# Latent attention: softmax sums by one GpSimd add per exponential tile and sixteen sums over keys on TensorE

## What was changed

Each exponential tile holds two neighbouring tiles of 128 keys for two heads. GpSimd now adds these two into one of four `two_keys` homes, one add per tile, for all queries; VectorE has no adds left. `add_keys` is called for every two exponential tiles (all four heads, 256 keys), 16 times instead of 4, and accumulates in PSUM. It runs one pair of tiles behind `weigh_values`, in the same batches. ScalarE's slot, VectorE's division and the load of the down weights wait on the new counters. The `stop` flag of the values' matmuls moves to the last sum of a quad.

```diff
-        key_sums = [[latent.home[:, at:at + 2 * OWN]... for at in (2 * b * 2 * OWN, second)] ...]
+        two_keys = [latent.home[:, at:at + 2 * OWN].rearrange("p (e q) -> p e q", e=2)
+                    for at in (0, 2 * OWN, 4 * OWN, latent.FREE)]
...
@@ SyncE, ahead of the down weights' load
+            sp.wait_ge(quarter_done, SHARES)
-            sp.wait_ge(total_done, QUADS)
+            sp.wait_ge(total_done, 4 * QUADS)
...
@@ GpSimd
             for j in range(B_TILES):
                 pool.wait_ge(exp_done, j + 1)
-                if two == 0:
-                    if quad >= 2:
-                        pool.wait_ge(total_done, quad - 1)
-                    pool.tensor_tensor(total, half[0], half[1], ALU.add).then_inc(pool_added, 1)
-                else:
-                    pool.wait_ge(pool_added, adds_before(j - 1))
-                    pool.tensor_tensor(total, total, half[0], ALU.add).then_inc(pool_added, 1)
-                    pool.wait_ge(pool_added, adds_before(j) + 1)
-                    pool.tensor_tensor(total, total, half[1], ALU.add).then_inc(pool_added, 1)
+                if j >= 4:
+                    pool.wait_ge(total_done, j // 2 - 1)
+                probs_of = probs[j % SLOTS]
+                pool.tensor_tensor(two_keys[j % 4], probs_of[:, :, 0:OWN], probs_of[:, :, OWN:2 * OWN],
+                                   ALU.add).then_inc(keys_added, 1)
...
@@ ScalarE, ahead of exponential i
-                    act.wait_ge(pool_added, adds_before(i - SLOTS + 1))
-                    if shared_before(i - SLOTS + 1):
-                        act.wait_ge(dve_added, shared_before(i - SLOTS + 1))
+                    act.wait_ge(keys_added, i - SLOTS + 1)
...
@@ VectorE: add_exponentials and all its calls go; divide waits on the new count
-                dve.wait_ge(total_done, quad + 1)
+                dve.wait_ge(total_done, 4 * quad + 4)
...
@@ TensorE
-                                     start=tile == 0, stop=tile == TILES - 1, tile_position=(0, h * HEAD_DIM1))
+                                     start=tile == 0, stop=False, tile_position=(0, h * HEAD_DIM1))
...
-            def add_keys(quad):
-                pe.wait_ge(pool_added, adds_before(8 * quad + 8))
-                if shared_before(8 * quad + 8):
-                    pe.wait_ge(dve_added, shared_before(8 * quad + 8))
+            def add_keys(j):
+                quad, two = divmod(j, 4)
+                pe.wait_ge(keys_added, 2 * j + 2)
                 for h in range(QUAD):
                     last = pe.matmul(sums[quad % 2][h * HEAD_DIM1:(h + 1) * HEAD_DIM1, OWN:2 * OWN], ones[:],
-                                     key_sums[quad % 2][h // 2][:, h % 2, :], start=True, stop=True,
-                                     tile_position=(0, h * HEAD_DIM1))
+                                     two_keys[(2 * j + h // 2) % 4][:, h % 2, :],
+                                     start=False, stop=two == 3, tile_position=(0, h * HEAD_DIM1))
...
                     for behind in range(behind, i - 1):
+                        if behind % 2 == 0 and behind:
+                            add_keys(behind // 2 - 1)
                         weigh_values(behind // 2, behind % 2)
                     behind = i - 1
-                if kind == "b" and i >= 11 and i % 8 == 3:
-                    add_keys(i // 8 - 1)
             for behind in range(behind, B_TILES):
+                if behind % 2 == 0:
+                    add_keys(behind // 2 - 1)
                 weigh_values(behind // 2, behind % 2)
-            add_keys(QUADS - 1)
+            add_keys(B_TILES // 2 - 1)
```

More of the change, by code:

```diff
@@ L2024, in latent_attention @@
         own_tables = sparse.first[:, 2 * SEQ:2 * (SEQ + OWN)].rearrange("p (x t) -> p x t", x=2)
-        key_sums = [[latent.home[:, at:at + 2 * OWN].rearrange("p (e q) -> p e q", e=2) for at in (2 * b * 2 * OWN, second)]
-                    for b, second in ((0, 2 * OWN), (1, latent.FREE))]
+        two_keys = [latent.home[:, at:at + 2 * OWN].rearrange("p (e q) -> p e q", e=2)
+                    for at in (0, 2 * OWN, 4 * OWN, latent.FREE)]
         values = s.sb("values", [P, TILES, DIM])
@@ L2059, in latent_attention @@
         b_done, exp_done, pv_done = s.sem("b_done"), s.sem("exp_done"), s.sem("pv_done")
-        pool_added, dve_added, total_done = s.sem("pool_added"), s.sem("dve_added"), s.sem("total_done")
+        keys_added, total_done = s.sem("keys_added"), s.sem("total_done")
         out_done, joined = s.sem("out_done"), s.sem("joined")
@@ L2069, in latent_attention @@
         LEAD = 12
-        SHARED = 2
         wd, wv, wu = (slice(q * DIM, (q + 1) * DIM) for q in range(3))
@@ L2098, in latent_attention @@
         PLACE = {tile: n for n, tile in enumerate(ORDER1)}
[L2100 to L2115, removed]
         def ring_of(kind, i):
@@ L2233, in _ @@
             for j in range(B_TILES):
-                quad, pair, two = b_tile(j)
-                total, half = key_sums_at(j, 0)
                 pool.wait_ge(exp_done, j + 1)
-                if two == 0:
-                    if quad >= 2:
-                        pool.wait_ge(total_done, quad - 1)
-                    pool.tensor_tensor(total, half[0], half[1], ALU.add).then_inc(pool_added, 1)
-                else:
-                    pool.wait_ge(pool_added, adds_before(j - 1))
-                    pool.tensor_tensor(total, total, half[0], ALU.add).then_inc(pool_added, 1)
-                    pool.wait_ge(pool_added, adds_before(j) + 1)
-                    pool.tensor_tensor(total, total, half[1], ALU.add).then_inc(pool_added, 1)
+                if j >= 4:
[3 more added lines that the diff above has]
+                                   ALU.add).then_inc(keys_added, 1)
             inverse_deviation(pool, own_norm, slice(0, OWN_TILES), 0)
@@ L2376, in pick_latents @@
                                                  in1=own_lat[:], op0=ALU.mult, op1=ALU.add).then_inc(picked, 1)
[L2378 to L2394, removed]
             def multiply(n):
@@ L2476, in _ @@
                     join_top(quad)
-                if i > LEAD:
-                    add_exponentials(i - LEAD - 1)
                 if i == 25:
@@ L2482, in _ @@
                     low_output(0)
-            add_exponentials(19)
             divide(1)
-            for j in range(20, 23):
-                add_exponentials(j)
             low_output(1)
-            add_exponentials(23)
             dve.wait_ge(o_hi_done, 1)
             dve.tensor_tensor(wo_lo, latent.out, wo_hi.bitcast(F32), ALU.subtract).then_inc(o_lo_done, 1)
-            for j in range(24, 28):
-                add_exponentials(j)
             sparse.low_weights(dve, 0, 0)
-            add_exponentials(28)
             divide(2)
-            for j in range(29, 32):
-                add_exponentials(j)
             low_output(2)
@@ L2600, in weigh_values @@
                     pe.wait_ge(val_copied, TILES)
+                    pe.wait_ge(ones_done, 1)
                 if two == 0 and x == 0 and quad >= 2:
@@ L2609, in weigh_values @@
                                      probs[(2 * j + h // 2) % SLOTS][:, h % 2, x * OWN:(x + 1) * OWN],
-                                     start=tile == 0, stop=tile == TILES - 1, tile_position=(0, h * HEAD_DIM1))
+                                     start=tile == 0, stop=False, tile_position=(0, h * HEAD_DIM1))
                 last.then_inc(pv_done, 1)
-            def add_keys(quad):
-                if quad == 0:
-                    pe.wait_ge(ones_done, 1)
-                pe.wait_ge(pool_added, adds_before(8 * quad + 8))
-                if shared_before(8 * quad + 8):
-                    pe.wait_ge(dve_added, shared_before(8 * quad + 8))
+            def add_keys(j):
+                quad, two = divmod(j, 4)
+                pe.wait_ge(keys_added, 2 * j + 2)
                 for h in range(QUAD):
                     last = pe.matmul(sums[quad % 2][h * HEAD_DIM1:(h + 1) * HEAD_DIM1, OWN:2 * OWN], ones[:],
-                                     key_sums[quad % 2][h // 2][:, h % 2, :], start=True, stop=True,
-                                     tile_position=(0, h * HEAD_DIM1))
+                                     two_keys[(2 * j + h // 2) % 4][:, h % 2, :],
+                                     start=False, stop=two == 3, tile_position=(0, h * HEAD_DIM1))
                 last.then_inc(total_done, 1)
```

## The program it belongs to

```python
# 16 heads; q, k of 16 columns each, v of 32
attn = jnp.einsum('bqhd,bkhd->bhqk', q, k) * scale
attn = jax.nn.softmax(attn, axis=-1)          # exp(...) / sum over keys
out = jnp.einsum("bhqk,bkhd->bqhd", attn, v)
out = out.reshape(b, s, d) @ wo
```

## The kernel as it stood

| what | value |
|---|---|
| median of 2 runs | 1138.08 us |
| the profiled execution's own time | 1135.27 us |
| its span on the slowest core | 1133.5 us |
| busy PE, DVE, ACT, POOL | 952.1, 746.5, 341.5, 224.9 us |
| exponentials of latent attention | 32, from 961.0 to 1023.5 us of the span |
| first and last add for the softmax sums on POOL | 962.1 and 1030.1 us |
| output of latent attention added to the stream (first DVE add) | 1040.9 us |

### One profiled run, no edit

How to read it: one execution, slowest core, us unless ns; L and a number is a source line. 1 busy time by engine, 2 the same in 40 slices (tenths; PEclk the granted TensorE clock), 3 DMA queues, 4 the chain that set the end, 5 groups by cost and what they waited for, 6 DMA issues and landing times. The chain is left out here.

```text
span 1133.5 us, 12908 instructions; the slowest of 8 cores (1124.0 to 1133.5 us)
## 1 busy us (share of the span) xinstructions
PE 952.1 (84%) x4860; PEld 779.5 (69%) x4860; DVE 746.5 (66%) x1177; ACT 341.5 (30%) x539; POOL 224.9 (20%) x337
## 2 busy tenths in 40 slices
PE   4996638867866999999999999999999735775996
PEld 4884436756755888888888888888888523333994
DVE  5687885777567676665667666656644726777686
ACT  2565323331312222222122222221222213562441
POOL 0001587864002000000000000000000112973131
PEclk9997859998957999999999999999999755777898
DMA  5136322120307301122111111110000486202410
GB/s 150 53 115 180 68 60 49 40 61 14 89 19 173 95 21 56 56 56 57 56 48 36 29 56 56 56 56 1 1 1 1 80 172 152 76 1 93 169 38 19
DMA packets 52006, 73.91 MB, mean 65 GB/s; under 512 B 21800, under 2 KB 36936, under 8 KB 50280
## 3 DMA queue, kind: packets, MB, share of 16 engines
q1 hardware_dynamic: 51656, 72.56, 24.3%
q10 hardware_dynamic: 288, 0.52, 0.1%
HBM read 61.52 MB, written 10.22 MB: 63 GB/s over the span
## 5 line engine op out<-in xcount | busy, mean ns | idle before, releaser
L301 DVE TENSOR_TENSOR fp_hidden<-fp_gelu,fp_up 128x512 f32<-128x512 f32 x64 | 43.8, 686 | 127.7 <-PE fp_up L76 127.7
L121 POOL TENSOR_TENSOR k_rstd<-k_var,k_power 128x4 f32<-128x4 f32 x4 | 4.0, 1008 | 578.5 <-DVE k_var L115 578.5
L274 DVE TENSOR_TENSOR k_stream<-k_stream,fp_down 128x512 f32<-128x512 f32 x128 | 87.6, 686 | 43.4 <-PE fp_down L76 41.7
L348 ACT ACTIVATE fp_gelu<-fp_gate 128x512 f32<-128x512 f32 x64 | 38.1, 597 | 256.9 <-PE fp_gate L76 256.9
L74 PE MATMUL fp_gate<-fp_feat_hi,fp_w_hi 128*128 128x512 f32 x256 | 101.5, 396 | 6.0 <-POOL fp_w_lo L223 3.0
L76 PE MATMUL fp_gate<-fp_feat_hi,fp_w_lo 128*128 128x512 f32 x256 | 101.2, 395 | 0.0
L75 PE MATMUL fp_gate<-fp_feat_lo,fp_w_hi 128*128 128x512 f32 x256 | 101.1, 395 | 0.0
L74 PE MATMUL fp_up<-fp_feat_hi,fp_w_hi 128*128 128x512 f32 x256 | 99.7, 390 | 0.0
L75 PE MATMUL fp_up<-fp_feat_lo,fp_w_hi 128*128 128x512 f32 x256 | 99.6, 389 | 0.0
L76 PE MATMUL fp_up<-fp_feat_hi,fp_w_lo 128*128 128x512 f32 x256 | 99.6, 389 | 0.0
L74 PE MATMUL fp_down<-fp_w_hi,fp_h_hi 128*128 128x512 f32 x256 | 99.6, 389 | 0.0
(11 more groups left out here) (363 smaller groups left out, 2184.2 us busy)
## 6 DMA issues: line engine op xcount, KB each, us to landing
f_early<-codes SPq DMA_DIRECT2D x8, 768.0 KB
f_early<-scales SPq DMA_DIRECT2D x8, 768.0 KB
fp_words<-codes SPq DMA_DIRECT2D x8, 768.0 KB
fp_scale<-scales SPq DMA_DIRECT2D x8, 768.0 KB
la_first<-w_sparse SPq DMA_DIRECT2D x4, 1024.0 KB, 7.7
k_stream<-w_sparse SPq DMA_DIRECT2D x4, 1024.0 KB, 7.8
k_home<-w_sparse SPq DMA_DIRECT2D x4, 1024.0 KB, 5.8
f_early<-qkv SPq DMA_DIRECT2D x6, 576.0 KB, 8.1
```

What stands on the lines that cost most here:

```text
L274: dve.tensor_tensor(tile, tile, down_ps[j][:], ALU.add).then_inc(added, 1)
L301: dve.tensor_tensor(hidden[:, c, :], gelu[:, c, :], up_ps[c][:], ALU.mult).then_inc(product_done, 1)
L348: act.activation(gelu[:, c, :], gate_ps[c][:], ACT.Gelu_apprx_tanh).then_inc(gelu_done, 1)
```

## Measured

Run time stayed within half a per cent, down by 0.46%.

The kernel takes 1133.17 us (median of 14 runs), the kernel before 1137.29 us (median of 13 runs in the same sessions). The ratio is 0.9954, with a 95% interval of 0.9934 to 0.9973: 5.2 us faster (3 to 8). Four of the 14 runs of the changed kernel fell in a slower state of the chip, with a lower granted clock on one half of its cores (1205.57 to 1223.42 us); the ratio leaves such runs out and the plain medians do not, so the ratio is the figure to use. The profiled execution took 1131.99 us, with a span of 1130.2 us on its slowest core (core 4; before it was core 3).

A forecast was written before the change was run, and what follows sets the result against it. The prediction took the loop over exponential tiles in latent attention to bound the kernel. Its terms, +3.5 for added matmul groups, -3 and -5.5 for two waits, summed to -5 us: 1133 us, range 1128 to 1139.

The forecast's parts named there:

- The added groups of matmuls lengthen the loop by 3.5 us: Exponential loop, TensorE: about six of 12 added groups hold back the next scores, +3.7 to +6.5 us, counted as +3.5.
- Freeing GpSimd in the first half buys nothing: Loop's first half: GpSimd is busy 17.53 of 18 us, but waits run between TensorE's scores and VectorE's maxima; no gain by itself.
- ScalarE's wait of 3.14 us for VectorE's division goes, -3 us: Loop's second half: ScalarE waits for an att tile because VectorE's division stands behind its own adds; removing them gives -3 us.
- The wait of 7.86 us ahead of the last sum goes, of which 5.5 us is kept: After the last values: TensorE no longer waits for VectorE's last add; -5.5 us kept after GpSimd's last add and lag.
- the allowance for GpSimd's lag: At the last sum: GpSimd's last add (1.26 us) and its lag behind nine exponentials leave 5.5 of 7.86 us gained.
- The output projection starts earlier by as much, and is otherwise unchanged: Behind the last sum over keys: the projection starts earlier by the 5.5 us kept, and the rest shifts unchanged.
- GpSimd's adds at 40 us where 67 had been spent: Exponential tiles: one 1.26 us GpSimd add per tile, 40 us in all where 67 us were spent.
- its way to the other side: Strongest slower case: low-clock groups all exposed +6.5, batches waiting for GpSimd +3, waits only -8: 1140 us; no separate chance given.

## Review

### Why the prediction was right, and where its terms were not

The prediction gave 1133 us, 5 us less than before; the kernel took 1133.17 us, and the ratio to the kernel before, 0.9954 (0.9934 to 0.9973), is 5.2 us (3 to 8). The cause was right and the size of the sum came out, but that it came out so closely is luck: of its terms one all but failed and one was too large, and two effects that it did not have made up for most of that. The main cause of the measured outcome is that VectorE no longer adds exponentials. With these adds alone left out of the kernel before, it took 1125.66 us, ratio 0.9895 or 12 us less; with them put back into the changed kernel, beside GpSimd's full adds, it took 1142.99 us, ratio 1.0044 or 10 us more than the changed one. About half of the 12 us is given back: by the groups of ones matmuls that TensorE now has in the loop (six of the twelve added), and by GpSimd, which alone must now keep up with the exponentials and falls behind.

Step by step, with the stage cut into its pieces (means of eight cores; "loop" is from the first exponential to the last maximum over keys, "tail" from there to the last exponential):

- **The added groups of matmuls lengthen the loop by 3.5 us.** Right in size. The loop as a whole went from 41.8 to 44.1 us, 2.2 by the unrounded means. With 4 groups instead of 16 in the changed kernel it was 40.2 us, and 43.6 and 44.0 in two kernels with all 16 at the same granted clock (0.84; one halves GpSimd's last 16 adds, one puts VectorE's adds back): 3.4 to 3.8 us. About 0.9 of that is the joining of the maxima, told next, and not the groups' own time.
- **Freeing GpSimd in the first half buys nothing.** Probably too strong. The loop with 4 groups and the light GpSimd (40.2 us) is 1.6 us shorter than before at the same clock (41.8); the eight loops of either kernel lie over 4 us apart, so the difference is about twice its own standard error (0.8 us, an estimate from that scatter). Most of it can be read: the joining of the maxima, an operation of VectorE on 128x8 elements in the chain that leads to the next quad's exponentials. On the slowest core it took 1.29 and 0.93 us beside GpSimd's adds, and 0.17 in the changed kernel with GpSimd idle at that moment. VectorE's timeline, of the kernel before (first fence) and of the changed one (second):

```profile
968.60 1.29 DVE L2426 TENSOR_TENSOR att_top<-att_half_top 128x8 f32<-128x8 f32 x1
...
985.57 0.93 DVE L2426 TENSOR_TENSOR att_top<-att_half_top 128x8 f32<-128x8 f32 x1
```

```profile
968.74 0.17 DVE L2382 TENSOR_TENSOR att_top<-att_half_top 128x8 f32<-128x8 f32 x1
...
987.25 0.17 DVE L2382 TENSOR_TENSOR att_top<-att_half_top 128x8 f32<-128x8 f32 x1
```

  Summed over its three times in the loop and averaged over the cores it was 2.0 us before, 1.2 in the changed kernel (on five of the eight cores one of the three still falls beside an add, 0.76 to 1.29 us) and 0.5 with 4 groups. The 1.5 us between 2.0 and 0.5 are nearly the 1.6; the joining was not changed by itself, so that it is the cause is read and not shown.
- **ScalarE's wait of 3.14 us for VectorE's division goes, -3 us.** This is the step that failed. The wait went (0.26 is left), but the stretch from the last maximum to the last exponential went from 18.7 to 18.4 us, not to 15.7. It came back as a new wait: TensorE, before it weighs the next tiles, waits 2.18 us for a GpSimd add (1.8 to 3.2 on the eight cores), cannot start the next score tiles, and ScalarE stands idle for 2.27 (2.3 to 4.0). The prediction charged GpSimd's lag only to the end of the stage. The lag has two parts in the trace of the slowest core: four adds took 9.3 us beside VectorE's two wide subtractions where four take 4.96 in the loop, and GpSimd had stood idle for 3.50 us ahead of them until TensorE freed a home. On three cores without that second part TensorE still waited 1.8 to 1.9 us; kernels with more homes, or with the subtractions elsewhere, were not tried. With GpSimd's last 16 adds at half size and every instruction in its place, that stretch was 15.1 us on every core and the kernel 4.6 us faster than the changed one; with the adds full and TensorE waiting for them only at a quad's end it was 14.7.
- **The wait of 7.86 us ahead of the last sum goes, of which 5.5 us is kept.** Right in mechanism, and a little too large: from the last exponential to the last sum over keys it is 4.7 us where 9.1 stood, so 4.4. With the halved adds it is 2.3, so the allowance for GpSimd's lag was the right kind of term.
- **The output projection starts earlier by as much, and is otherwise unchanged.** A term was missed: from the last sum to the first add of the output it took 5.4 us instead of 6.9. Before, TensorE came to it after 7.86 idle microseconds; its matmuls start 0.43 us apart at first, at the low level of the clock (1.2 of 2.4 GHz), and 0.23 apart later, 0.66 of full speed in the mean. Now it comes after 0.86, and they start 0.26 apart throughout, at 0.81. All eight cores began the projection at the low level before, none does in the changed kernel; on six of them the matmuls are 0.23 apart from the start. The windows of the kernel before (first fence) and of the changed one (second), columns as busy time by engine, clock, DMA share and GB/s:

```profile
1033.40:1040.90 7.50, 7.50 (x26) 5.93 (x23) 4.81 (x5) 0.41 (x1) 0.00 (x0) 0.66 0.77 281
```

```profile
1029.40:1035.30 5.90, 5.90 (x26) 4.92 (x23) 4.83 (x5) 0.41 (x1) 0.00 (x0) 0.81 0.67 210
```

So the sum was +3.5, -3, -5.5, which is -5, and measured +2.2, -0.3, -4.4, -1.4, which is -3.9 us in the stage of the profiled executions and -5.2 (3 to 8) in the timed ones. The prediction was too hopeful by 2.7 us in the tail and by 1.1 behind it; against that stood 1.3 us in the loop and 1.4 in the projection that it did not see. That they nearly cancel is luck. The 1.3 us between the stage's -3.9 and the timed -5.2 lie within the interval and are not explained.

Two figures of the prediction do not hold by themselves. It put GpSimd's adds at 40 us where 67 had been spent: they took 44.2 and 58.7. And its way to the other side let the lag eat most of the last wait and still booked -8 us; with most of 7.86 gone some 7 at most is left of the two waits together. That way, 1140 us with every batch waiting for GpSimd, was the right mechanism at a smaller size: one wait of 1.8 to 3.2 us in mid-tail and shorter ones at the end, rather than one per batch.

### What to carry to other kernels

- When work moves from a shared engine to one engine, the wait that ends there is only half the question: the engine that is left must keep the pace of what feeds it, and a matmul batch that waits for it in order stops the score tiles behind it as well. Here that returned most of a 3 us gain, and a version in which GpSimd has half the work in the last two quads was 4.6 us faster still (it leaves sums out, so it shows what the lag costs and is not a way to get it back).
- Two engines that split one elementwise job do not get two engines' speed when their operations stretch each other. Here a 128x320 add of VectorE took 0.48 us with GpSimd idle and 1.39 to 1.44 beside its 128x512 adds. Read the same operation with and without the other engine busy before a split is priced.

### What the runs showed of the hardware

- VectorE and GpSimd operations with two inputs in SBUF lengthen each other, wide ones up to threefold and a tiny one eightfold. A 128x2048 subtraction on VectorE took 3.35 us beside GpSimd's 128x512 adds and 2.28 alone; such an add took 3.32 us beside it and 1.27 alone; a 128x320 add on VectorE took 1.39 to 1.44 against 0.48; an operation on 128x8 elements took up to 1.4 against 0.17. The Trainium skill, SBUF — State Buffer, "SBUF: two separate sides" and "Who interferes with whom", says that such an instruction of VectorE reads its second input through the port pair shared with GpSimd, that this pair is an exclusive lock, and that whoever starts first has it for the whole instruction while the other blocks. The traces agree: the excess of VectorE's wide subtraction (3.35 - 2.28 = 1.07 us) is less than one GpSimd add, and that of the GpSimd add (3.32 - 1.27 = 2.05) less than one subtraction. The maxima, which read PSUM alone, kept their 1.22 us per tile through all of it.
- TensorE's granted clock followed what it had done just before. In the kernel before, where all eight cores waited 6.5 to 7.9 us ahead of the projection, its first matmuls took 0.63 us, 0.43 apart, the low level (1.2 GHz of 2.4), and later ones 0.39, 0.23 apart; so it was too with four groups of ones matmuls, after waits of 2.8 to 3.9 us. In the changed kernel, after waits of at most 1.14 us, no core began it at the low level. From the last sum over keys to the output's first add it took 6.9, 7.2 and 5.4 us. Two cores of the changed kernel (4 and 5) had matmuls 0.26 us apart all through, a granted clock of 0.81, and took 5.8 us where the other six took 5.3.
